# A pair mask with twelve single buffers and no GpSimd pass, X spilled tile by tile, a residual sum on ScalarE, and twelve DMA additions moved into the norm

## The chip, the cores and the metric

The kernel runs on one core of one Trainium2 chip. The time is device microseconds from start to end of one execution; lower is better. One core has TensorE (PE in the profile, PEld its weight loads), VectorE (DVE), ScalarE (ACT), GpSimd (POOL), SyncE (SP, here only an issuer of DMAs) and 16 DMA engines that all queues share.

## The reference

Four layers work on x, 1250 nodes by 512 features, and each adds its result to x:

```python
edge_index = jnp.stack([src, dst])                       # 20,000 edges
x = x + _L0_gnn_ref(_layernorm(x), src, dst, ...)        # messages over edges, segment sum, two small matmuls
x = x + _L0_ffn_ref(_layernorm(x)[None], ...)[0]         # inside: xn = norm(x)*gamma + beta; each node goes to one
                                                         # of 64 experts; it returns its own input x + y
x = x + _L1_gnn_ref(_layernorm(x), edge_index, ...)      # 4 blocks: conditional norm, sparse attention, MLP
x = x + _L1_ffn_ref(_layernorm(x)[None], ...)[0]         # ternary weights, SwiGLU
```

Since `_L0_ffn_ref` returns input plus y and its input is already a norm of x, the second line is x + (x - mean)·rstd + scale·y. The attention of a block:

```python
scores = jnp.einsum('ehd,ehd->eh', q[src], k[dst])
ex = jnp.exp(scores - smax[src])                         # softmax over the edges of one src
out = segment_sum(attn[:, :, None] * v[dst], src, num_segments=N)
```

## The kernel before

Nodes lie as P = 125 partitions by NT = 10 tiles, `T.X` is x in SBUF. A float32 matmul is three products of high and low fp32r halves; ACT writes a high half, DVE the low half as the difference.

The sparse attention is run as a dense one of 1250 by 1250 with an additive mask, the logarithm of how many edges a pair of nodes has, and about -1e30 where there is none. The counts are built in DRAM, in two arrays `pairs[0]` and `pairs[1]`, by 160 indirect DMAs of GpSimd that add (`pair_adds`). Each waits until the addition two before it has landed:

```python
if n >= 2:
    pool.wait_ge(T.pair_added[a], 16 * (n // 2))
nc.gpsimd.indirect_dma_start(pairs[a][:, :], ..., T.E.late_cnt[:, c:c + 1], None, compute_op=ALU.add)
```

The first 68 go among the edge work, 14 into the stage of the node update, and 78 into `experts`.

The program is a row of stages with a barrier between them, and within a stage each engine goes through its own list in program order; they wait for each other on semaphores. The stages that the change touches, with their place in the profiled execution:

- `expert_norm` (589.8 to 626.4 us): ACT writes z = (X - mean)·rstd tile by tile; GpSimd adds z to `T.X` (L733); DVE takes the statistics of z and makes xf from it (L760, L763); TensorE transposes xf and scores it.
- `route` (to 665.5) chooses an expert for each node.
- `experts` (to 955): weights come through `w_ring`; ACT makes spline tables (`tab`, L1228); at the end SP stores the result as `y_d` (L1063), and GpSimd, once all 78 additions have landed and y_d is stored, gathers y_d back in node order, ten tiles (L1075). DVE adds it to X (L1376) and takes statistics of X, and ACT writes the normed rows `first_rows`.
- `rows_stage("first", "qkv")` (955.7 to 1120.7): the conditional norm of the first block, then 24 units of TensorE work (12 of q, 12 of k, L1432: `order` in the code counts them), then V (from L1441). In the same stage the mask is built from the counts, tile by tile: two loads of 125x1250 float32 (0.625 MB each) into `pair_c` and `pair_m`, DVE adds them and takes the row maximum (`count`, L1890), DVE makes the cover of the empty pairs (L1896) and raises the counts to 1 (L1897), ACT takes the logarithm (L1779), GpSimd subtracts (L1642), SP stores the tile to `mask_d`. Tables say behind which unit each step stands:

```python
COUNT_AT = (6, 6, 7, 8, 9, 10, 12, 14, 16, 18)
COVER_AT = (6, 7, 8, 9, 10, 11, 13, 15, 17, 19)
LN_AT = (7, 8, 9, 10, 11, 12, 14, 16, 18, 20)
MASK_SET = (0, 1, 2, 3, 0, 1, 2, 3, 1, 3)
```

There are four sets of two buffers. A set's next load waits for the store of its last mask, and SP, which issues loads and stores in one order, stands at that wait. `wide` splits each of these transfers in two DMAs (lines L142 and L143). After unit 12 has begun, SP also loads the next weights in `late` (`cw`, `bvo`, `set_b_raw`) and waits for `cw`.

## Time and profile before

| | |
|---|---|
| median of 3 runs | 2891.27 us (2888.83 to 2891.71) |
| profiled execution, its own time | 2904.57 us |
| its span on the core | 2902.8 us |
| mean granted TensorE clock | 0.939 |
| busy: PE, DVE, ACT, POOL | 2523.5, 1878.7, 1376.8, 1175.7 us |
| DMA | 220.33 MB, 76 GB/s over the span |

TensorE is busy for 87% of the span, but that is a mean over stages with different limits. The stages of the change are those in which it is busy least. A time in the profile is counted from the span's start; "idle before" is how long the engine stood ahead of an instruction, and the name behind the arrow is what ended it. The profiled execution took 13.3 us longer than the median.

### The profile page before, as it was taken

How to read it: one execution, taken by the hardware profiler on the slowest of the kernel's cores; microseconds unless marked ns; L12 is line 12 of the kernel's file. 1: busy time of each engine (PE TensorE's matmuls, PEld its weight loads, DVE VectorE, ACT ScalarE, POOL GpSimd, SP SyncE). 2: the span in 40 equal slices, each digit the busy share in tenths (PEclk: the TensorE clock that was granted, in tenths of full speed). 3: DMA queues.
4: the chain of work that ended last, by engine and by line, in shares of the span. 5: the costliest groups of instructions: out<-in, count | busy, mean ns of one | idle time of the engine just before them, and what ended most of it. 6: DMA issues, size and time to landing. Idle time of an engine off the chain costs nothing. (4 is left out here: it accounts for less than half of the span.)

```text
span 2902.8 us, 38742 instructions
## 1 busy us (share of the span) xinstructions
PE 2523.5 (87%) x13585; PEld 2168.3 (75%) x13585; DVE 1878.7 (65%) x3535; ACT 1376.8 (47%) x2744; POOL 1175.7 (41%) x868
## 2 busy tenths in 40 slices
PE   3899999747775658999999999989989989998999
PEld 3687887546565547897887887878978878877997
DVE  2799999573641855777636766556776367677762
ACT  1566665421244524665435655445654356654431
POOL 2788888833776131226003234012261022363420
PEclk9999999868778779999999999999999999999999
DMA  8444344228444661102203011111022020131101
GB/s 249 87 82 89 75 83 90 19 95 276 112 115 125 180 192 55 36 18 70 69 20 87 18 54 43 61 53 35 18 56 76 25 79 27 33 93 34 55 12 35
DMA packets 171815, 220.33 MB, mean 76 GB/s; under 512 B 111530, under 2 KB 120165, under 8 KB 164204
## 3 DMA queue, kind: packets, MB, share of 16 engines
q1 hardware_dynamic: 84873, 189.35, 22.5%
q0 software_dynamic: 86752, 28.51, 5.9%
q8 instruction: 111, 1.82, 0.3%
q14 instruction: 79, 0.65, 0.1%
HBM read 177.10 MB, written 40.15 MB: 75 GB/s over the span
## 5 line engine op out<-in xcount | busy, mean ns | idle before, releaser
L2165 POOL TENSOR_SCALAR prob<-prob,rden,linked 125x1250 f32<-125x1250 f32 x160 | 223.6, 1398 | 855.9 <-DVE rden L2132 855.9
L580 POOL DMA_INDIRECT pairs<-late_cnt,late_idx x160 | 343.4, 2146 | 128.9 <-DMA pairs<-late_cnt,late_idx 85.0
L2083 ACT CAST prob_high<-ps 125x375 fp32r<-125x375 f32 (+1 forms) x480 | 230.9, 503 | 266.9 <-PE ps L2045 266.6
L2124 DVE CUSTOM_DVE_ANT_0 prob<-ps,mask 125x1250 f32<-125x1250 f32 x160 | 233.1, 1457 | 128.6 <-PE ps L2021 109.4
L2137 DVE TENSOR_TENSOR prob_low<-ps,prob_high 125x375 fp32r<-125x375 f32 (+1 forms) x480 | 269.8, 585 | 46.5 <-ACT prob_high L2083 46.5
L339 POOL DMA_INDIRECT Hg<-h_rows,dsti x160 | 230.5, 1441 | 123.0 <-issue 99.5
L2034 PE MATMUL ps<-ident,prob 125*125 125x125 f32 x1600 | 252.4, 273 | 17.2 <-POOL prob L2165 10.6
L2034 PEld LDWEIGHTS ps<-ident,prob 125*125 125x125 f32 x1600 | 232.4, 187 | 29.7 <-POOL prob L2165 22.9
L539 PE MATMUL ps<-onehot,mhi 125*128 125x512 f32 (+1 forms) x960 | 246.4, 365 | 5.5 <-DVE onehot L427 5.3
L539 PE MATMUL ps<-onehot,mlo 125*128 125x512 f32 (+1 forms) x960 | 239.7, 358 | 0.0
L2075 ACT ACTIVATE prob<-prob,top 125x1250 f32<-125x1250 f32 x160 | 214.7, 1342 | 44.9 <-DVE top L2124 35.8
L2045 PE MATMUL ps<-prob_high,v_high 125*128 125x376 f32 (+1 forms) x480 | 211.1, 440 | 4.7 <-ACT qT L2087 3.0
L2021 PE MATMUL ps<-k_high,q_high 128*125 128x512 f32 (+1 forms) x480 | 174.2, 363 | 26.2 <-DVE q_low L2113 18.9
L539 PEld LDWEIGHTS ps<-onehot,mhi 125*128 125x128 f32 x960 | 159.0, 191 | 42.2 <-issue 12.6
L539 PEld LDWEIGHTS ps<-onehot,mlo 125*128 125x128 f32 x960 | 158.0, 191 | 28.3
L2021 PE MATMUL ps<-k_low,q_high 128*125 128x512 f32 (+1 forms) x480 | 172.4, 359 | 0.0
L2021 PE MATMUL ps<-k_high,q_low 128*125 128x512 f32 (+1 forms) x480 | 171.6, 357 | 0.0
L2045 PE MATMUL ps<-prob_low,v_high 125*128 125x376 f32 (+1 forms) x480 | 169.1, 352 | 0.0
L2045 PE MATMUL ps<-prob_high,v_low 125*128 125x376 f32 (+1 forms) x480 | 169.0, 352 | 0.0
L427 DVE TENSOR_SCALAR onehot<-iota_n,srcf 125x1250 fp32r<-125x1250 int16 x120 | 120.4, 1025 | 26.0 <-PEq L72 13.8
L2310 POOL TENSOR_SCALAR neg<-raw,qsc 128x128 bf16<-128x128 f32 x132 | 78.7, 615 | 119.2 <-DVEq L2332 119.2
L2021 PEld LDWEIGHTS ps<-k_high,q_high 128*125 128x125 f32 x480 | 90.9, 189 | 47.9 <-DVE q_low L2113 20.6
(405 smaller groups left out, 5995.9 us busy)
## 6 DMA issues: line engine op xcount, KB each, us to landing
mask<-mask_d SPq DMA_DIRECT2D x40, 546.9 KB
sg_wd<-L_ffn_Wd SPq DMA_DIRECT2D x32, 512.0 KB, 6.7
w_ring<-L_ffn_Wd SPq DMA_DIRECT2D x16, 1024.0 KB, 14.3
w_ring<-L_ffn_Wu SPq DMA_DIRECT2D x16, 1024.0 KB, 6.1
pairs<-zeros POOLq DMA_DIRECT2D x18, 625.0 KB, 26.8
keyrow<-keys_d SPq DMA_DIRECT2D x40, 244.1 KB
kept<-g_d SPq DMA_DIRECT2D x40, 224.0 KB
g_d<-kept SPq DMA_DIRECT2D x30, 224.0 KB
```

Source lines behind the costliest of these rows:

```text
L339: nc.gpsimd.indirect_dma_start(Hg[:, g % 2, j, :, :].rearrange("p c f -> p (c f)"), None, h_rows[:, :], bass.IndirectOffsetOnAxis(dsti[:, ...
L427: v.tensor_scalar(onehot[:, j, :], T.iota_n[0:P, :], srcf[:, column(g, j):column(g, j) + 1], None, ALU.is_equal).then_inc(hot_ready, 1)
L539: ins = nc.tensor.matmul(agg_chunk(T, a, c), part[:, u, j, a * 128:(a + 1) * 128], onehot[:, j, n0:n0 + nn], start=first and k == 0 and c < 2,
L580: nc.gpsimd.indirect_dma_start(pairs[a][:, :], bass.IndirectOffsetOnAxis(T.E.late_idx[:, c:c + 1], 0), T.E.late_cnt[:, c:c + 1], None, com ...
L2021: ins = nc.tensor.matmul(S(u)[0:P, n0:n0 + nn], M.qr[x][:, b % 2, i * P:(i + 1) * P], M.k[y][:, h, n0:n0 + nn], start=n == 0, stop=n == 2)
L2034: ins = nc.tensor.transpose(T.ps[0:P, 3 + s % 4, i * P:(i + 1) * P], M.prob[:, (FIRST[b] + i) % RING, j * P:(j + 1) * P], T.ident[0:P, 0:P])
L2045: ins = nc.tensor.matmul(T.ps[:, 7, 0:w], M.v[x][:, j, h * DH:(h + 1) * DH], M.pt[y][:, s % 3, 0:w], start=j == 0 and n == 0, stop=j == NT ...
L2075: s.activation(M.prob[:, u % RING, :], M.prob[:, u % RING, :], ACT.Exp, bias=M.top[:, u % RING:u % RING + 1], scale=-1.0, accum_out=M.den[ ...
L2083: s.copy(M.pt[0][:, n % 3, 0:w], T.ps[0:P, 3 + n % 4, 0:w]).then_inc(high, 1)
L2124: v.tensor_tensor_reduce(M.prob[:, r, :], S(u)[0:P, 0:N], M.mask[:, it % MASKS, :], 1.0, 3.0e38, ALU.add, ALU.min, M.top[:, r:r + 1]).then ...
L2137: v.tensor_tensor(M.pt[1][:, n % 3, 0:w], T.ps[0:P, 3 + n % 4, 0:w], M.pt[0][:, n % 3, 0:w].bitcast(F32), ALU.subtract).then_inc(low, 1)
L2165: nc.gpsimd.tensor_scalar(M.prob[:, r, :], M.prob[:, r, :], M.rden[:, r:r + 1], T.linked[:, it:it + 1], ALU.mult, ALU.mult).then_inc(norme ...
```

## The change

Five edits, of which the first is the core.

1. The mask. Twelve single buffers, `pair_a` to `pair_m`, in place of four sets of two: a tile's two loads go where a buffer is free. L1896, L1897 and the GpSimd pass are gone. The logarithm gets a tiny bias (log(count + 1e-18)), a second pass of ACT makes the cover of it (Relu of -1e28·log - 1e28, which is zero for any count from 1 on), and DVE subtracts. The tables of places and SP's order are new.
2. X is spilled to `x_d` by SP tile by tile in `experts`, right behind each tile's addition, no more as one transfer in the rows stage.
3. The ten GpSimd passes X += z are gone. X becomes X·(1 + rstd) - mean·rstd on ACT, ten passes in `experts` behind the tiles of `turned_tile` and ahead of `tab`; DVE's addition L1376 waits for it. One small instruction more on DVE makes 1 + rstd.
4. Twelve of the additions go from `experts` to `expert_norm`.
5. Waits that guard buffers (ACT at unit 12 and in V, DVE in V) are adapted.

```diff
-LATE = (EARLY_ADDS, EARLY_ADDS + 14, ET)
+LATE = (EARLY_ADDS, EARLY_ADDS + 14, EARLY_ADDS + 26, ET)
...
                 @block.gpsimd
                 def _(pool):
-                    for t in range(NT):
-                        pool.wait_ge(z_ready, t + 1)
-                        nc.gpsimd.tensor_tensor(T.X[:, t, :], T.X[:, t, :], z[:, t, :], ALU.add).then_inc(z_added, 1)
+                    late_adds(pool, nc, T, pairs, 1)
 
...
-                    v.scalar_tensor_tensor(shift[:], T.mv[:, :, 0], -1.0, T.rstd[:], ALU.mult, ALU.mult).then_inc(stats_s, 1)
+                    v.tensor_scalar(R.gain[:], T.rstd[:], 1.0, None, ALU.add)
+                    v.scalar_tensor_tensor(R.shift[:], T.mv[:, :, 0], -1.0, T.rstd[:], ALU.mult, ALU.mult).then_inc(stats_s, 1)
...
+                    for t in range(NT):
+                        sp.wait_ge(added, t + 1)
+                        wide(sp, x_d[t * P:(t + 1) * P, :], T.X[:, t, :], T.spilled)
...
-                    late_adds(pool, nc, T, pairs, 1)
+                    late_adds(pool, nc, T, pairs, 2)
...
+                    for t in range(NT):
+                        s.activation(T.X[:, t, :], T.X[:, t, :], ACT.Identity, bias=R.shift[:, t:t + 1],
+                                     scale=R.gain[:, t:t + 1]).then_inc(x_summed, 1)
...
+                            dve.wait_ge(x_summed, t + 1)
...
+COUNT_AT = (3, 4, 5, 6, 8, 9, 12, 13, 15, 17)
+LOG_AT = (4, 5, 6, 7, 9, 10, 13, 14, 16, 18)
+CAP_AT = (5, 6, 8, 9, 10, 11, 14, 16, 18, 19)
+TINY, BIG = 1.0e-18, 1.0e28
...
                 if masks:
-                    load_pairs(0)
-                    load_pairs(1)
-                    wide(sp, x_d.rearrange("(t p) d -> p t d", p=P), T.X, T.spilled)
+                    for t in range(4):
+                        load_pairs(t)
+                    sp.wait_ge(T.spilled, 32 * NT)
+                    load_pairs(4)
+                    load_pairs(5)
                     wide(sp, g_d.rearrange("(t p) d -> p t d", p=P), M.first, T.spilled)
-                    sp.wait_ge(T.spilled, 64)
-                    load_pairs(2)
-                    load_pairs(3)
-                    store_mask(0)
-                    store_mask(1)
-                    load_pairs(4)
-                    store_mask(2)
-                    load_pairs(5)
-                    store_mask(3)
+                    for t in range(4):
+                        store_mask(t)
+                    sp.wait_ge(mask_out[0], 32)
                     load_pairs(6)
+                    store_mask(4)
+                    sp.wait_ge(mask_out[1], 32)
+                    load_pairs(7)
                 late(sp, cw_ready, cw_next, made, a_in, unit_made, v_in)
                 if masks:
-                    load_pairs(7)
-                    store_mask(4)
                     store_mask(5)
+                    sp.wait_ge(mask_out[2], 32)
                     load_pairs(8)
-                    store_mask(6)
-                    store_mask(7)
+                    sp.wait_ge(mask_out[3], 32)
+                    sp.wait_ge(mask_out[5], 32)
                     load_pairs(9)
-                    store_mask(8)
-                    store_mask(9)
-                    for k in range(4):
-                        sp.wait_ge(mask_out[k], 32 * MASK_SET.count(k))
+                    for t in range(6, NT):
+                        store_mask(t)
+                    for t in range(NT):
+                        sp.wait_ge(mask_out[t], 32)
...
                 if masks:
-                    for t in range(NT):
-                        c, m = M.pair_c[MASK_SET[t]], M.pair_m[MASK_SET[t]]
-                        pool.wait_ge(empty, t + 1)
-                        pool.wait_ge(logd, t + 1)
-                        nc.gpsimd.tensor_tensor(c[:], m[:], c[:], ALU.subtract).then_inc(mask_made, 1)
+                    nc.gpsimd.memset(M.tiny[:], TINY).then_inc(consts, 1)
+                    nc.gpsimd.memset(M.far[:], -BIG).then_inc(consts, 1)
...
                 def logarithm(t):
-                    act.wait_ge(floor, t + 1)
-                    s.activation(M.pair_c[MASK_SET[t]][:], M.pair_c[MASK_SET[t]][:], ACT.Ln).then_inc(logd, 1)
+                    if t == 0:
+                        act.wait_ge(consts, 2)
+                    act.wait_ge(counted, t + 1)
+                    s.activation(M.pair_c[t][:], M.pair_c[t][:], ACT.Ln, bias=M.tiny[0:P, :]).then_inc(logd, 1)
+                    act.wait_ge(logd, t + 1)
+                    s.activation(M.pair_m[t][:], M.pair_c[t][:], ACT.Relu, bias=M.far[0:P, :], scale=-BIG).then_inc(capped, 1)
...
-                def count(t):
-                    k = MASK_SET[t]
-                    dve.wait_ge(pair_in[k], 64 * (MASK_TURN[t] + 1))
-                    v.tensor_tensor_reduce(M.pair_c[k][:], M.pair_c[k][:], M.pair_m[k][:], 1.0, 0.0, ALU.add, ALU.max,
-                                           M.pair_top[:, t:t + 1]).then_inc(summed_up, 1)
-
-                def cover(t):
-                    k = MASK_SET[t]
-                    dve.wait_ge(summed_up, t + 1)
-                    v.tensor_scalar(M.pair_m[k][:], M.pair_c[k][:], 0.5, BIG, ALU.is_lt, ALU.mult).then_inc(empty, 1)
-                    v.tensor_scalar(M.pair_c[k][:], M.pair_c[k][:], 1.0, None, ALU.max).then_inc(floor, 1)
+                def masking(n):
+                    for t in range(NT) if masks else ():
+                        if n == COUNT_AT[t]:
+                            c = M.pair_c[t][:]
+                            dve.wait_ge(pair_in[t], 64)
+                            v.tensor_tensor_reduce(c, c, M.pair_m[t][:], 1.0, 0.0, ALU.add, ALU.max,
+                                                   M.pair_top[:, t:t + 1]).then_inc(counted, 1)
+                    for t in range(NT) if masks else ():
+                        if n == CAP_AT[t]:
+                            c = M.pair_c[t][:]
+                            dve.wait_ge(capped, t + 1)
+                            v.tensor_tensor(c, M.pair_m[t][:], c, ALU.subtract).then_inc(mask_made, 1)
```

What stands where, as the two programs list it. First ACT, in the first rows stage; before from what it takes of unit 3, after from unit 4 (`qT` is what it takes of a q unit, `y_high` the high half of a normed tile, `set_a_high` that of k's weights, `pair_c` a tile's counts). Before:

```order
L1769 ACTIVATE qT<-ps,bqk 128x500
L1751 CAST y_high<-ps 128x4x125
L1769 ACTIVATE qT<-ps,bqk 128x374 x2
L1751 CAST y_high<-ps 128x4x125
L1769 ACTIVATE qT<-ps,bqk 128x374 x2
L1779 ACT_TABLE_LOAD
L1779 ACTIVATE pair_c_88<-pair_c_88 125x1250
L1731 CAST set_a_high<-set_a_raw 128x512 x4
L1769 ACTIVATE qT<-ps,bqk 128x376
L1779 ACTIVATE pair_c_89<-pair_c_89 125x1250
```

After:

```order
L1771 ACTIVATE qT<-ps,bqk 128x374
L1784 ACT_TABLE_LOAD
L1784 ACTIVATE pair_a<-pair_a,tiny 125x1250
L1786 ACTIVATE pair_l<-pair_a,far 125x1250
L1771 ACTIVATE qT<-ps,bqk 128x374
L1753 CAST y_high<-ps 128x4x125
L1784 ACTIVATE pair_b<-pair_b,tiny 125x1250
L1786 ACTIVATE pair_m<-pair_b,far 125x1250
L1771 ACTIVATE qT<-ps,bqk 128x374
L1784 ACTIVATE pair_c<-pair_c,tiny 125x1250
L1786 ACTIVATE pair_k<-pair_c,far 125x1250
L1771 ACTIVATE qT<-ps,bqk 128x374
```

The first logarithm stands behind unit 4 in place of unit 7, each has a second pass behind it, and the split of the weights comes after four tiles instead of one.

SP in the same stage, at the three loads of `late` (`cw`, `bvo`, `set_b_raw`). Before, from the loads of tile 6 (into `pair_c_90` and `pair_m_94`) to the first half of a mask's store:

```order
L142 DMA pair_c_90<-pairs 112x1250
L143 DMA pair_c_90<-pairs 13x1250
L142 DMA pair_m_94<-pairs 112x1250
L143 DMA pair_m_94<-pairs 13x1250
L2183 DMA cw<-L_gnn_cond 17x1024 x3
L2201 DMA bvo<-L_gnn_bv 125x512
L2202 DMA set_b_raw<-L_gnn_wv 128x2048
L142 DMA pair_c_91<-pairs 112x1250
L143 DMA pair_c_91<-pairs 13x1250
L142 DMA pair_m_95<-pairs 112x1250
L143 DMA pair_m_95<-pairs 13x1250
L142 DMA mask_d<-pair_c_88 112x1250
```

After, from the loads of tile 6 (into `pair_j` and `pair_a`) on:

```order
L141 DMA pair_j<-pairs 112x1250
L142 DMA pair_j<-pairs 13x1250
L141 DMA pair_a<-pairs 112x1250
L142 DMA pair_a<-pairs 13x1250
L141 DMA mask_d<-pair_e 112x1250
L142 DMA mask_d<-pair_e 13x1250
L141 DMA pair_f<-pairs 112x1250
L142 DMA pair_f<-pairs 13x1250
L141 DMA pair_b<-pairs 112x1250
L142 DMA pair_b<-pairs 13x1250
L2203 DMA cw<-L_gnn_cond 17x1024 x3
L2221 DMA bvo<-L_gnn_bv 125x512
```

The store of mask 4 (`pair_e`) and the loads of tile 7 (`pair_f` and `pair_b`) have moved from behind the loads of `late` to ahead of them.

GpSimd from the node update to `route`. Before:

```order
L580 DMA pairs<-late_cnt,late_idx 1562628x1 x14
L611 UNCONDITIONAL_BRANCH
L72 ISA
L729 UNCONDITIONAL_BRANCH
L733 TENSOR_TENSOR X<-X,z 125x512 x10
L723 UNCONDITIONAL_BRANCH
L72 ISA
```

After:

```order
L579 DMA pairs<-late_cnt,late_idx 1562628x1 x14
L610 UNCONDITIONAL_BRANCH
L71 ISA
L727 UNCONDITIONAL_BRANCH
L579 DMA pairs<-late_cnt,late_idx 1562628x1 x12
L721 UNCONDITIONAL_BRANCH
L71 ISA
```

Twelve additions stand where the ten passes over X were; in `experts` the row of 78 additions ahead of the gathers has become one of 66.

## Rows read from the trace of the kernel before

**Rows 1.** Windows: stretch, length; PE, PEld, DVE, ACT, POOL busy; PEclk; DMA share; GB/s

```profile
589.80:626.40 36.60, 11.13 (x80) 9.87 (x80) 32.06 (x64) 17.22 (x36) 13.18 (x10) 0.62 0.04 14
...
912.00:958.00 46.00, 0.00 (x0) 0.00 (x0) 18.81 (x51) 13.75 (x24) 20.44 (x15) 0.54 0.45 122
...
1018.00:1089.60 71.60, 39.07 (x145) 34.34 (x146) 35.66 (x41) 17.81 (x24) 24.16 (x8) 0.74 0.65 190
```

**Rows 2.** Waits of PE from 957 to 1121: us in total, times, longest

```profile
PE ps L1432 <- DVE k_low L1884: 31.3, 5, 11.6
```

**Rows 3.** Waits of SP's queue in the same stretch

```profile
SPq L142 <- POOL pair_c L1642: 43.6, 7, 17.9
...
SPq L142 <- DMA cw<-L_gnn_cond: 12.8, 1, 12.8
```

**Rows 4.** Timeline of DVE, rows stage: start, us, what, idle before it

```profile
1007.02 7.83 DVE L1840 TENSOR_TENSOR set_a_low<-set_a_raw,set_a_high 128x512 fp32r<-128x512 f32 x4
...
1031.43 2.63 DVE L1890 CUSTOM_DVE_ANT_0 pair_c<-pair_c,pair_m 125x1250 f32<-125x1250 f32 x1 [2.92 <-DMA pair_m<-pairs]
...
1078.43 1.46 DVE L1890 CUSTOM_DVE_ANT_0 pair_c<-pair_c,pair_m 125x1250 f32<-125x1250 f32 x1 [7.14 <-DMA pair_m<-pairs]
```

**Rows 5.** Timeline of SP: issue of the loads of tiles 5 and 9

```profile
1022.06 1.14 SPq L142 DMA_DIRECT2D pair_c<-pairs  x1
...
1070.46 0.30 SPq L142 DMA_DIRECT2D pair_c<-pairs  x1
```

**Rows 6.** Instructions on the tile pair_c: ns min/median/max, first and last start

```profile
L1890 DVE CUSTOM_DVE_ANT_0 pair_c<-pair_c,pair_m x10: 1450/1461/2962, 999.8 to 1078.4; 125x1250 f32<-125x1250 f32 x10
L1896 DVE TENSOR_SCALAR pair_m<-pair_c x10: 796/806/3370, 1001.2 to 1080.3; 125x1250 f32<-125x1250 f32 x10
...
L1779 ACT ACTIVATE pair_c<-pair_c x10: 1237/1247/1255, 1004.5 to 1081.9; 125x1250 f32<-125x1250 f32 x10
L1642 POOL TENSOR_TENSOR pair_c<-pair_m,pair_c x10: 2819/2877/3879, 1005.9 to 1083.3; 125x1250 f32<-125x1250 f32 x10
```

**Rows 7.** Timeline of ACT: unit 4 and the table load ahead of the logarithms

```profile
996.01 0.57 ACT L1769 ACTIVATE qT<-ps,bqk 128x374 f32<-128x374 f32 x1 [1.49 <-PE ps L1432]
...
1003.23 1.28 ACT L1779 ACT_TABLE_LOAD   x1
```

**Rows 8.** Timeline of PE: the first product of V

```profile
1089.57 1.09 PE L1441 MATMUL ps<-set_b_high,y_high 128*125 128x512 f32 x4
```

**Rows 9.** Timeline of POOL: an addition amid weight loads, the twelfth last, the first gather

```profile
710.01 1.99 POOL L580 DMA_INDIRECT pairs<-late_cnt,late_idx  x1 [7.20 <-DMA pairs<-late_cnt,late_idx]
...
893.67 1.97 POOL L580 DMA_INDIRECT pairs<-late_cnt,late_idx  x1 [1.04 <-DMA pairs<-late_cnt,late_idx]
...
928.82 1.27 POOL L1075 DMA_INDIRECT w_ring<-y_d,r_slot  x1 [2.55 <-issue]
```

**Rows 10.** The ten stores of y_d, line L1063 of SP

```profile
L1063 SPq DMA_DIRECT2D y_d<-xs x10: 326/604/1043, 908.5 to 914.8; - x10
...
DMA to landing us min/median/max: 2.1/3.6/4.7
```

**Rows 11.** Timelines of expert_norm: ACT, POOL, DVE

```profile
597.80 7.16 ACT L800 ACTIVATE z<-X,en_shift,rstd 125x512 f32<-125x512 f32 x10 [0.72 <-DVE en_shift L747]
...
598.70 13.18 POOL L733 TENSOR_TENSOR X<-X,z 125x512 f32<-125x512 f32 x10 [13.54 <-ACT z L800]
...
607.27 3.49 DVE L760 SCALAR_TENSOR_TENSOR xf<-z,mv,gam 125x512 f32<-125x512 f32 x2
610.68 1.75 DVE L763 SCALAR_TENSOR_TENSOR xf<-xf,rstd,bet 125x512 f32<-125x512 f32 x1
612.35 0.74 DVE L760 SCALAR_TENSOR_TENSOR xf<-z,mv,gam 125x512 f32<-125x512 f32 x1
```

**Rows 12.** Waits of ACT from 665 to 915

```profile
ACT tab L1228 <- DMA sel<-L_ffn_splines: 16.2, 1, 16.2
```

More of the change, by code:

```diff
@@ L39 @@
 ZEROING = 16 * (-(-N // 128) + 1)
-BIG = 1.0e30
 class Stage:
@@ L707, with expert_norm @@
 NGRP = OVERS + NX // WG
-def expert_norm(nc, T, A, xf, sc, sgnT, sigs, pairs):
+def expert_norm(nc, T, A, xf, sc, sgnT, sigs, R, pairs):
     tsum = T.E.tsum
@@ L799, in _ @@
                     for t in range(NT):
-                        s.activation(z[:, t, :], T.X[:, t, :], ACT.Identity, bias=shift[:, t:t + 1],
+                        s.activation(z[:, t, :], T.X[:, t, :], ACT.Identity, bias=R.shift[:, t:t + 1],
                                      scale=T.rstd[:, t:t + 1]).then_inc(z_ready, 1)
@@ L1395, in expert_layer @@
         R.slot = sb("r_slot", [P, NT], I32); R.scale = sb("r_scale", [P, NT])
+        R.gain = sb("r_gain", [P, NT]); R.shift = sb("r_shift", [P, NT])
         R.ring = ctx.enter_context(nc.sbuf_tensor("w_ring", [128, RG, WG, D], F32, side="right"))
@@ L1404, in expert_layer @@
                 sigs = c3.enter_context(nc.sbuf_tensor("sigs", [128, KD, NX + NCL], BF16))
-                expert_norm(nc, T, A, xf, sc, sgnT, sigs, pairs)
+                expert_norm(nc, T, A, xf, sc, sgnT, sigs, R, pairs)
             route(nc, T, A, xf, sc, xs_d, R, pairs)
@@ L1805, in _ @@
                 take(4)
+                logarithms(4)
                 take(5)
                 high(NT - 1)
+                logarithms(5)
                 for n in range(6, len(order)):
                     take(n)
-                    for t in range(NT) if masks else ():
-                        if n == LN_AT[t]:
-                            logarithm(t)
+                    logarithms(n)
                     if n == 7 and three:
@@ L1826, in _ @@
                         if masks and t == 0:
-                            act.wait_ge(mask_out0, 64)
+                            act.wait_ge(mask_made, 7)
+                        if masks and t == 2:
+                            act.wait_ge(mask_made, 8)
                         if masks and t == 4:
-                            act.wait_ge(mask_out1, 96)
+                            act.wait_ge(mask_made, 9)
+                        if masks and t == 7:
+                            act.wait_ge(mask_made, 10)
                         s.copy(M.v[0][:, t, :], M.y[:, t % 4, :]).then_inc(v_top, 1)
@@ L1885, in finish @@
                                                M.k[0][:, f, n0:n0 + nn].bitcast(F32), ALU.add, ALU.subtract).then_inc(taken, 1)
[L1887 to L1897 removed]
+                def masking(n):
[5 more added lines that the diff above has]
+                                                   M.pair_top[:, t:t + 1]).then_inc(counted, 1)
+                    for t in range(NT) if masks else ():
+                        if n == CAP_AT[t]:
+                            c = M.pair_c[t][:]
+                            dve.wait_ge(capped, t + 1)
+                            v.tensor_tensor(c, M.pair_m[t][:], c, ALU.subtract).then_inc(mask_made, 1)
                 if source == "attn":
@@ L1920, in _ @@
                 low(NT - 2)
+                masking(3)
                 finish(4)
@@ L1923, in _ @@
                 low(NT - 1)
+                masking(4)
+                masking(5)
                 for n in range(6, len(order)):
                     finish(n)
-                    for t in range(NT) if masks else ():
-                        if n == COUNT_AT[t]:
-                            count(t)
-                        if n == COVER_AT[t]:
-                            cover(t)
+                    masking(n)
                     if n == 7 and three:
@@ L1949, in _ @@
                             if masks and t == 1:
-                                dve.wait_ge(mask_out2, 64)
+                                dve.wait_ge(mask_out[4], 32)
+                            if masks and t == 4:
+                                dve.wait_ge(mask_out[7], 32)
                             if masks and t == 6:
-                                dve.wait_ge(mask_out3, 96)
+                                dve.wait_ge(mask_out[9], 32)
+                            if masks and t == 8:
+                                dve.wait_ge(mask_out[8], 32)
                             v.tensor_tensor(M.v[1][:, t - 1, :], M.y[:, (t - 1) % 4, :], M.v[0][:, t - 1, :].bitcast(F32),
```

46 lines of the change are left out of this document (23 added, 23 removed).

## The prediction, made before the changed kernel ran

> **What bounds the kernel now.** The page of the profile says that TensorE is busy for 87% of the span, so a saving counts only where it stands. I read the windows by stage first. Three stretches that the change touches have TensorE far from full [rows 1]: `expert_norm` (11.1 us of 36.6, while DVE is busy for 32.1), the gather of the experts' result (nothing of 46.0) and the second half of the first rows stage (39.1 of 71.6, at a granted clock of 0.74). Then the waits: in that rows stage TensorE stands 31.3 us ahead of units of k for DVE, in five pieces [rows 2]. DVE runs its list in order, and the counts of the mask tiles stand in that list; in the timeline of DVE they wait for their loads [rows 4]. The loads are late because SP stands 43.6 us for GpSimd's masks and 12.8 us for `cw` [rows 3]: with four sets of buffers a load must follow a store. So the loop is load, DVE, ACT, GpSimd, store, next load. It takes from 1031.4, when tile 5 is counted, to 1078.4, when tile 9 is: 47.0 us for four tiles, 11.8 each, where its arithmetic is 1.46 + 2 x 0.81 on DVE, 1.25 on ACT and 2.88 on GpSimd [rows 6].
>
> **The mask.** Removed is 2.88 us of GpSimd and 2 x 0.81 of DVE per tile; added is one more ACT pass, which I price like the logarithm at 1.25, and one DVE pass with two inputs of the same size, at most the 1.46 of the count [rows 6]. The table load of 1.28 us [rows 7] stays a single one: the second function comes right behind the first ten times, and the new program lists one load ahead of the first logarithm. DVE is even, ACT pays 12.5 us more for ten tiles. What counts is when loads can start.
>
> The front of the stage first. ACT takes unit 4 until 996.6 and can then begin, with 1.28 for the table [rows 7] and 2.5 for the first tile. So the first tile is done at 1000.5. Unit 5 and the high half of tile 9 follow until 1002.1; DVE makes the low half and then the second count (1.46) until 1004.3; from there three tiles' passes (6 x 1.25) and what ACT takes of units 6 and 7 (2 x 0.57) with gaps make 9.0, so four tiles are done at 1013.4. Only then comes the split of k's weights, 2.1 us, so it ends at 1015.5, and DVE ends its halves at 1016.2. Before, DVE needed 7.83 us for these four instructions, from 1007.0 to 1014.9 [rows 4], beside a pass of GpSimd. Behind them DVE has a count and three subtractions, 5.8 us, until 1022. The first unit of k begins at about 1021 against 1018 before: this part gains nothing.
>
> From there the loads decide. SP issues tile 6 when mask 3 is made and mask 0 stored, at 1023; a load took 9.4 us from issue to use for tile 5 and 8.0 for tile 9 [rows 4, 5], so it is used at 1032.5. Tile 7's issue follows the store of mask 4, near 1029.5, its use 1039. The wait for `cw` ends at about 1040 (before at 1047.5; its 12.8 us [rows 3] begin earlier now). Tile 8 is used at 1050.5. Tile 9 needs the store of mask 5 landed, so it is issued at 1047.5 and used at 1056. From the use of tile 9 to V it was 1089.57 - 1078.43 = 11.1 us [rows 4, 8]; the new table puts that count one unit earlier and takes GpSimd out, so I take 12. V starts at 1068, **21.6 us** earlier. Bounds: the bytes still to move from 1023 are four tiles' loads (5.0 MB), some 1.5 MB of weights and three stores, 8.4 MB. At this stretch's mean of 190 GB/s [rows 1] that takes 44 us, with V 12 later at 1079 (10.6 saved). Without the stores, and at the rate that its share of 0.65 implies, 292 GB/s, it is 22 us, and with 11 behind it V is at 1056 (33.6 saved if nothing else waits). V's own steps and the attention keep their length.
>
> At one place a rule speaks against this: the Trainium skill, "ScalarE: Activation LUTs", section "Rules for kernel authors", wants relu and max on VectorE. By the rows the ACT pass costs 1.25 and a single-input DVE pass 0.81 [rows 6]; were the four early tiles' covers on DVE, ACT would reach the weights 5 us sooner and DVE later by 3.2, a gain of at most 1.8 us in a part where k's first unit waits for both.
>
> **The spill of X.** Its 2.5 MB went out inside the rows stage, ahead of the third tile's loads. At 0.29 MB per us that is 8.8 us of DMA in the stage's front, which is taken out; as the front is set by ACT now, I give it nothing. In `experts` it lies in a stretch where the DMA share is 0.45 and the rate 122 GB/s [rows 1], each tile behind its own addition. That cover holds unless the gathers slow down; without it, it costs up to 8.8.
>
> **The norm.** GpSimd's ten passes ran from 598.7 for 13.2 us, into DVE's work on xf: two instructions of L760 took 3.49 and one of L763 1.75, where the next took 0.74 [rows 11]. Three at an issue pace of 0.66 are 2.0, and they took 5.08: 3.1 us lost on DVE, which carries this stage. With GpSimd's passes gone they come back, less 0.15 for the one small instruction: **3.0 us**, bounds 0 and 3.1. The Trainium skill, "SBUF — State Buffer", section "Who interferes with whom", has a two-input DVE instruction contend with a GpSimd instruction that reads SBUF; here the trace agrees (3.49 for two against 0.74 for one). By that page DVE in its two-port modes also holds up the making of GpSimd's descriptors, which would stretch the twelve additions instead; that is the third rival below.
>
> The ten ACT passes over X in `experts` cost 7.2 us, like the ten over z [rows 11], and stand just ahead of the `tab` copy, which waits 16.2 us for its load [rows 12]. They are hidden; with a cover shorter than 7.2 they would cost the rest.
>
> **The twelve additions.** The gather began at 928.82 [rows 9], behind the last addition. Twelve fewer means that the row ends where the twelfth last began, 893.7 [rows 9], and then the gather waits for y_d: the stores are issued from 908.5 to 914.8 and land at most 4.7 us later [rows 10], so 919.5, and the gather starts at 919.8. That is **9.0 us**, bounds 6 (landing slower amid the spill's first pieces and the last additions) and 10 (median landing of 3.6). The rest, gathers, additions, spill and `first_rows`, keeps its length.
>
> **The sum.** 3.0 + 9.0 + 21.6 = 33.6 us. The profiled execution took 2904.57 us, so 2871.0 for its like; it stood 13.3 above the median of the runs, and I lay no part of that on these stages. Median: 2891.3 - 33.6 = **2857.7 us**.
>
> **Rivals.**
> 1. The loads stay bound. If DMA keeps to 190 GB/s, because stores and loads of the same stage cross, V starts at 1079 and the sum is 22.6: 2868.7; with the lower ends of norm and gather (0 and 6) 16.6 saved: 2874.7. For it: the share is only 0.65 although transfers are waiting [rows 1], and two waits for stores remain in SP's list. Against: there are twelve buffers, and three or four tiles can be under way. Chance 0.18.
> 2. The chain of SP is shorter than my walk, and only bytes count: V at 1056, sum 45.6, time 2845.7. For it: tiles 6 and 7 are now asked for ahead of the weights. Against: the wait for `cw` stands ahead of tile 8. Chance 0.13.
> 3. Slower: the twelve additions do not fit into `expert_norm`. The stage lasts 33.6 us after the saving, so each may take 2.8; they took about 2.3 in quiet stretches and 1.99 plus a wait of 7.2 amid the weight loads [rows 9]. If each took 7.5 there, the stage would end 56 us late, against the 33.6 won: 2914. It decides from about 5.6 each, where 12 x 2.8 more eats the sum. Against: the DMA share in this stage is 0.04 [rows 1], and the landing is what additions wait for; DVE's work there is two-input arithmetic and statistics, beside which GpSimd's passes finished within 13.2 us. Chance 0.04.
> 4. Nothing changes: TensorE's clock or the stage behind takes it all back. The next stage starts behind a barrier and has its own work in full, so a shift goes through to the end. Chance 0.03.
>
> **The numbers.** Mine has 0.62: 2848 to 2866 by itself. The range of 2844 to 2872 reaches over rival 2 and most of rival 1 and leaves out the rest. This kernel's runs spread by 0.1%, and 0.2%, 5.8 us, is about what a measurement can tell from no change. Faster by more: mine, rivals 1 and 2, 0.93; within: 0.03; slower: 0.04.
>
> **What would show it.** In `expert_norm`, xf instructions of 0.74 from the first on, the stage near 33.6 us, and additions at 2.3 us each. In `experts`, `tab` no later than now, the first gather behind y_d's landing and not behind an addition. In the rows stage, first logarithm near 997, k's first unit near 1021 and V near 1068 on the old scale (less the 12 us of earlier stages), TensorE's wait for DVE's k_low down from 31 to about 10 us. I am wrong if the additions in the norm wait for landings of 5 us or more, if the gathers of 1.5 us apart are held up by the spill, or if tile 9's use comes 20 us behind tile 8's because two stores hold its load.

## The result, and the profile after

The changed kernel takes 2881.55 us (median of 9 runs, 2873.22 to 2885.53), the kernel before 2891.47 (9 runs, 2888.83 to 2899.53). The ratio is 0.9956 with a 95% interval of 0.9943 to 0.9969: about 12.7 us faster (9 to 16.5), where 33.6 were forecast, and the time is above the range. The plain difference of the two medians is 9.9 us. The profiled execution took 2881.81 us, 22.8 less than that of before, so the two profiles show more than the runs do; where the rest lies is the first experiment.

Windows of the changed kernel, for the norm stage, the gather and the second half of the first rows stage; the columns are those of [rows 1]:

```profile
583.70:623.80 40.10, 11.13 (x80) 9.89 (x80) 29.04 (x65) 17.23 (x37) 32.10 (x13) 0.61 0.17 14
909.90:946.00 36.10, 0.92 (x9) 0.68 (x7) 19.14 (x51) 14.83 (x27) 13.84 (x10) 0.55 0.76 232
1009.50:1066.00 56.50, 34.92 (x150) 30.77 (x149) 23.52 (x31) 21.24 (x26) 0.00 (x0) 0.79 0.69 193
```

The norm stage is longer, 40.1 us against 36.6, though DVE is busy for 29.0 in place of 32.1; GpSimd is busy for 32.1. The rows stage is shorter, and its DMA rate is 193 GB/s, much as before (190). What the engines wait for in that stage, from 944 to 1066 or a little beyond, first PE, then SP, then DVE:

```profile
PE ps L1437 <- DVE k_low L1900: 21.5, 4, 14.0
...
SPq L141 <- DMA cw<-L_gnn_cond: 13.4, 1, 13.4
...
DVE pair_h L1908 <- DMA pair_c<-pairs: 14.5, 1, 14.5
DVE pair_j L1908 <- DMA pair_a<-pairs: 6.6, 1, 6.6
DVE pair_f L1908 <- DMA pair_b<-pairs: 5.4, 1, 5.4
```

TensorE still stands 21.5 us ahead of units of k (31.3 before, [rows 2]), 14.0 in one piece. DVE stands 14.5 us for tile 8, whose loads (`pair_h`, `pair_c`) SP could not issue before its 13.4 us for `cw` were over. The timelines of SP, DVE and PE give the times:

```profile
1036.49 1.16 SPq L141 DMA_DIRECT2D pair_h<-pairs  x1
...
1047.19 1.46 DVE L1908 CUSTOM_DVE_ANT_0 pair_h<-pair_h,pair_c 125x1250 f32<-125x1250 f32 x1 [14.51 <-DMA pair_c<-pairs]
...
1064.13 1.09 PE L1446 MATMUL ps<-set_b_high,y_high 128*125 128x512 f32 x4
```

Load 8 is issued at 1036.49 and used at 1047.19; V starts at 1064.13.

In the norm stage, the timelines of POOL and DVE:

```profile
604.10 2.34 POOL L579 DMA_INDIRECT pairs<-late_cnt,late_idx  x1 [0.30 <-issue]
606.74 9.64 POOL L579 DMA_INDIRECT pairs<-late_cnt,late_idx  x1 [0.30 <-issue]
616.68 1.96 POOL L579 DMA_INDIRECT pairs<-late_cnt,late_idx  x1 [0.30 <-issue]
...
601.19 1.41 DVE L757 SCALAR_TENSOR_TENSOR xf<-z,mv,gam 125x512 f32<-125x512 f32 x2
602.53 0.74 DVE L760 SCALAR_TENSOR_TENSOR xf<-xf,rstd,bet 125x512 f32<-125x512 f32 x1
...
613.79 0.74 DVE L762 SCALAR_TENSOR_TENSOR xf<-xf,rstd,bet 125x512 f32<-125x512 f32 x1
```

DVE's work on xf runs at 0.66 us a step from the first instruction on, as forecast, and ends at 614.53. But the tenth addition takes 9.64 us, where eleven take 1.96 to 2.37, and the last ends at 620.92. GpSimd's list is the last to end in this stage, 6.39 us behind DVE's row.

At the gather the releaser has changed from the additions to the stores of y_d, as forecast:

```profile
916.95 1.27 POOL L1075 DMA_INDIRECT w_ring<-y_d,r_slot  x1 [29.77 <-DMA y_d<-xs]
```

### The profile page after: what moved, and what is told of

Same layout as the page of the kernel before. It is cut to its first block and busy times, and to the rows that moved or that the text cites. A ratio compares the mean times of both kernels' runs of the same rounds, so it can differ in the third digit from the quotient of the medians.

```text
span 2880.0 us, 38762 instructions
## 1 busy us (share of the span) xinstructions
PE 2520.4 (88%) x13585; PEld 2166.2 (75%) x13585; DVE 1861.9 (65%) x3526; ACT 1396.8 (49%) x2764; POOL 1139.5 (40%) x850
## 5 line engine op out<-in xcount | busy, mean ns | idle before, releaser
L579 POOL DMA_INDIRECT pairs<-late_cnt,late_idx x160 | 351.1, 2195 | 125.5 <-DMA pairs<-late_cnt,late_idx 75.7
L2144 DVE CUSTOM_DVE_ANT_0 prob<-ps,mask 125x1250 f32<-125x1250 f32 x160 | 233.0, 1456 | 130.1 <-PE ps L2041 109.1
L538 PEld LDWEIGHTS ps<-onehot,mhi 125*128 125x128 f32 x960 | 158.4, 191 | 42.6 <-issue 13.4
L426 DVE TENSOR_SCALAR onehot<-iota_n,srcf 125x1250 fp32r<-125x1250 int16 x120 | 121.0, 1030 | 24.3 <-PEq L71 12.1
```

What stands on the lines that cost most here:

```text
L538: ins = nc.tensor.matmul(agg_chunk(T, a, c), part[:, u, j, a * 128:(a + 1) * 128], onehot[:, j, n0:n0 + nn], start=first and k == 0 and c < 2,
L579: nc.gpsimd.indirect_dma_start(pairs[a][:, :], bass.IndirectOffsetOnAxis(T.E.late_idx[:, c:c + 1], 0), T.E.late_cnt[:, c:c + 1], None, com ...
L2144: v.tensor_tensor_reduce(M.prob[:, r, :], S(u)[0:P, 0:N], M.mask[:, it % MASKS, :], 1.0, 3.0e38, ALU.add, ALU.min, M.top[:, r:r + 1]).then ...
```

## The experiments

Places in each profile are counted from the start of its own norm stage (ScalarE's first instruction there, `tsg`), since what lies ahead of it varied by up to 8 us between executions of unchanged code. Lengths in us: the norm stage to GpSimd's first instruction in `route`; the norm's start to the first gather; the first product of the conditional norm to V. The ratio is to the kernel before in runs of the same chip; times of different chips are compared by it, one thousandth being 2.9 us.

| kernel | norm stage | norm to gather | conditional norm to V | ratio, 95% interval |
|---|---|---|---|---|
| before, as shown | 36.7 | 339.0 | 131.5 | |
| before again | 38.0 | 336.3 | 130.1 | 1.0006 (0.9996 to 1.0016) |
| changed | 40.1 | 333.3 | 118.0 | 0.9956 (0.9943 to 0.9969) |
| additions back | 33.7 | 336.6 | 118.8 | 0.9948 (0.9934 to 0.9962) |
| wait for cw last | 40.1 | 330.7 | 119.4 | 0.9952 (0.9938 to 0.9967) |
| mask alone | 36.9 | 333.6 | 119.1 | 0.9961 (0.9948 to 0.9975) |
| eight additions | 33.8 | 325.2 | 118.4 | 0.9940 (0.9922 to 0.9958) |
| cw spread | 40.2 | 332.4 | 110.2 | 0.9932 (0.9916 to 0.9947) |
| spread, wait last | 40.2 | 332.3 | 109.1 | 0.9928 (0.9910 to 0.9945) |
| all three | 34.0 | 326.4 | 109.4 | 0.9903 (0.9887 to 0.9920) |
| six behind std | 42.1 | 332.0 | 116.9 | one run |
| spill whole | 40.5 | 329.6 | 117.8 | 0.9943 (0.9927 to 0.9958) |
| cover on DVE | 33.7 | 327.3 | 108.7 | 0.9903 (0.9885 to 0.9921) |

**The kernel before again**, with no edit.

> The kernel before once more, with its profile, as a control: how much of a difference is chance, and where the profiled execution of before (2904.57 us, 13.3 above the median) spent its extra time. Theory 1: the extra 13 us lie in the stretches that the change touches (last additions ahead of the gather, loads and masks of the first rows stage), so that a profile with a time near 2891 shows the first gather about 4 us and V about 10 us earlier than 928.8 and 1089.6. Theory 2: they lie elsewhere (edge phase or attention), gather and V stay within 3 us of those places when counted from the start of the expert stage. The ratio should be 1.000 within 0.002.

Its profiled execution took 2899.57 us. The stage from the conditional norm to V is within 1.4 us of the profile shown ahead (130.1 against 131.5). The gather is not:

```profile
911.09 1.96 POOL L580 DMA_INDIRECT pairs<-late_cnt,late_idx  x1 [2.04 <-DMA pairs<-late_cnt,late_idx]
920.32 1.27 POOL L1075 DMA_INDIRECT w_ring<-y_d,r_slot  x1 [7.27 <-DMA pairs<-late_cnt,late_idx]
```

It starts at 920.32, 8.5 us earlier than in [rows 9], and V at 1079.39, 10.2 earlier than in [rows 8]. Of these 10.2, 5.8 lie ahead of the norm, in work that no edit touches, 2.7 between the norm's start and the gather, and 1.4 in the rows stage. Neither theory holds as it was put. Theory 1 had the whole difference in the stretches of the change, and the larger part lies ahead of them. Theory 2 had gather and V within 3 us of their places counted from the start of the expert stage, and since this norm stage was 1.3 us longer, they come 3.9 and 5.6 us earlier from there. What stays of theory 1 is that the gather's place is a matter of when the last additions land. Some 5 us come back behind V: the whole is 5.0 us shorter. Against this second profile the changed kernel is 17.8 us shorter: 12.1 in conditional norm to V, 3.0 between the norm's start and the gather, 0.3 ahead of the norm, 2.5 behind V.

**Mask alone.** The changed kernel with GpSimd's X += z back, no sum on ScalarE, all 78 additions in `experts`; the spill tile by tile stays. The places that count:

```diff
-LATE = (EARLY_ADDS, EARLY_ADDS + 14, EARLY_ADDS + 26, ET)
+LATE = (EARLY_ADDS, EARLY_ADDS + 14, ET)
...
-                    late_adds(pool, nc, T, pairs, 1)
+                    for t in range(NT):
+                        pool.wait_ge(z_ready, t + 1)
+                        nc.gpsimd.tensor_tensor(T.X[:, t, :], T.X[:, t, :], z[:, t, :], ALU.add).then_inc(z_added, 1)
```

> The kernel before with the mask's part and the tile-by-tile spill alone: GpSimd adds X += z in the norm again, no sum on ScalarE, no additions in the norm. Theory 1: nearly the whole gain is the mask's: time 8 to 12 us below before, and the norm and the additions are worth nothing. Theory 2: mask and additions give about half each: time 4 to 7 us below before.

The ratio is 0.9961, 11.3 us below before; 0.0005 from the changed kernel, inside both intervals. Theory 1: the mask is the measured gain, and the other edits together are worth nothing that the time can tell (the intervals leave some 5 us either way).

**The additions back** in `experts`, the sum of X still on ScalarE:

```diff
-LATE = (EARLY_ADDS, EARLY_ADDS + 14, EARLY_ADDS + 26, ET)
+LATE = (EARLY_ADDS, EARLY_ADDS + 14, EARLY_ADDS + 14, ET)
```

> The changed kernel with the twelve additions back among those of the expert stage. Theory 1: in the norm they only lengthen it (one took 9.64 us beside DVE's work), and the experts' first products wait for weights anyway, so nothing is won or lost there; but the gather waits again for the last addition, 8 to 10 us later. Norm stage 6 us shorter, the experts' products at the same place within 1.5 us, gather 5 to 10 us later, time 5 to 10 us above the changed kernel. Theory 2: the row of additions ends before y_d is stored even with 78 (the profiled execution of before was unlucky); then the gather stays within 2 us and the time is the changed kernel's within 2.

The norm stage falls from 40.1 to 33.7 us. It was 36.7 before, 38.0 in the second profile of before and 36.9 with the mask alone, so the passes of GpSimd were worth 3.0 to 4.3 us, 3.0 by the forecast, and the twelve additions cost 6.4. Then the gather waits for the last addition again (ended 916.78, gather at 919.38, though the stores of y_d began at 898.29), 3.3 us later from the norm's start, where 5 to 10 were expected. The two cancel: 0.9948 against 0.9956. The expected 5 to 10 us in the time did not come either, and the experts were not held at one place by their weights: the first store of their result came 8.4 us earlier from the norm's start (315.5 in place of 323.9).

**Eight additions** in the norm and 70 in `experts`:

```diff
-LATE = (EARLY_ADDS, EARLY_ADDS + 14, EARLY_ADDS + 26, ET)
+LATE = (EARLY_ADDS, EARLY_ADDS + 14, EARLY_ADDS + 22, ET)
```

> The changed kernel with eight additions in the norm and 70 in the expert stage (12 and 66). In the profiles of two kernels the tenth of the twelve took 9.64 us, beside DVE's row of work on xf, and the norm waited for it. Theory 1: with eight the last is issued ahead of that, the norm is 6 to 7 us shorter, the experts end 5 to 9 us earlier, and with 70 the additions are landed by then: gather near 909 to 912 in place of 917, time 4 to 8 us below the changed kernel. Theory 2: what is won in the norm is lost again at the gather, since the row of additions ends only near 917 whatever is ahead of it: time within 2 us of the changed kernel.

All eight are short; the view of their line in the norm stage (ns min/median/max, first and last start):

```profile
L579 POOL DMA_INDIRECT pairs<-late_cnt,late_idx x8: 1964/1968/1974, 582.9 to 599.7; - x8
```

The gather still waits for y_d alone, in the timeline of POOL:

```profile
907.34 1.27 POOL L1075 DMA_INDIRECT w_ring<-y_d,r_slot  x1 [20.65 <-DMA y_d<-xs]
```

Norm to gather is 325.2, 8.1 us less than in the profile of the changed kernel, and 4.4 to 7.2 less than in the four others with twelve additions there (329.6 to 332.4). By the ratios the time is 4.6 us lower, and their intervals overlap, so by itself the time leaves it open. Within the trace theory 1 holds.

**Six additions behind the second standard deviation**, 72 in `experts`: GpSimd waits until DVE is about to begin on xf.

```diff
-LATE = (EARLY_ADDS, EARLY_ADDS + 14, EARLY_ADDS + 26, ET)
+LATE = (EARLY_ADDS, EARLY_ADDS + 14, EARLY_ADDS + 20, ET)
...
+                    pool.wait_ge(std_s, 2)
                     late_adds(pool, nc, T, pairs, 1)
```

> The changed kernel with six additions in the norm (and 72 in the expert stage), and GpSimd waiting in the norm until ScalarE has made the second standard deviation, so that the first of the six is issued as DVE begins its row of two-input work on xf. A look at why the tenth addition took 9.6 to 10.3 us while the eighth and ninth, beside the same work, took 2.3 to 2.4. Theory 1 (DVE's row holds an addition up, from some 5 us into the row on): one of the six, the third or so, begins within the row and ends 1.9 to 2.0 us behind the row's end. Theory 2 (it is the tenth of a row of additions that must wait, whatever DVE does): all six take 2.0 to 2.4 us.

The timeline of POOL, and the first and last step of DVE's row:

```profile
602.98 1.96 POOL L579 DMA_INDIRECT pairs<-late_cnt,late_idx  x1 [20.49 <-ACT std L805]
605.25 2.30 POOL L579 DMA_INDIRECT pairs<-late_cnt,late_idx  x1 [0.30 <-issue]
607.86 10.29 POOL L579 DMA_INDIRECT pairs<-late_cnt,late_idx  x1 [0.31 <-issue]
618.45 1.97 POOL L579 DMA_INDIRECT pairs<-late_cnt,late_idx  x1 [0.30 <-issue]
...
602.96 1.41 DVE L758 SCALAR_TENSOR_TENSOR xf<-z,mv,gam 125x512 f32<-125x512 f32 x2
...
615.56 0.75 DVE L763 SCALAR_TENSOR_TENSOR xf<-xf,rstd,bet 125x512 f32<-125x512 f32 x1
```

Now the third is held: it ends at 618.15, 1.84 us behind the end of DVE's row (616.31). So it is not the tenth of a row of additions, but the one that begins some 5 us into DVE's row. That DVE's row is what holds it is not separated by this run: the row stands at the same place of the norm stage in both kernels (it ends 30.9 us behind the stage's start), and TensorE and ScalarE work on the tiles of xf beside it. TensorE's last product there ends within 0.05 us of the held addition, in this kernel and in the changed one. What lets the first two pass beside the same instructions was not tried and stays open too.

**The wait for cw last.** SP's `wait_ge(cw_next, 48)` moved from the end of `late` to behind the last mask.

> The changed kernel with SP's wait for the landing of cw moved from ahead of the loads of tiles 8 and 9 to the end of its list. Theory 1 (this wait is what made the mask's term too large): load 8 is issued near 1023 in place of 1036.5, used near 1034 in place of 1047.2, V 8 to 12 us earlier, time 7 to 11 us below the changed kernel. Theory 2 (the DMA engines are the limit, rival 1): load 8 is issued earlier but lands no more than 3 us earlier, and the time is the changed kernel's within 3 us.

Load 8 was issued at 1023.72 instead of 1036.49 and used at 1048.18 instead of 1047.19. Nothing was won, theory 1 fell. The figures of theory 2 came true, but not its reason for the last part of the wait: the DMA share is 0.98 or more from 1015 to 1035, and then it falls while load 8 has still not landed; stretches of 5 us:

```profile
1030.00:1035.00 5.00, 3.80 (x21) 3.21 (x20) 1.18 (x2) 2.20 (x3) 0.00 (x0) 1.00 1.00 245
1035.00:1040.00 5.00, 0.00 (x0) 0.00 (x0) 0.00 (x0) 0.00 (x0) 0.00 (x0) 0.77 0.26 75
1040.00:1045.00 5.00, 0.00 (x0) 0.00 (x0) 0.00 (x0) 0.00 (x0) 0.00 (x0) 0.50 0.07 27
```

From 1040 to 1045 every engine of the core waits, and the DMA share is 0.07, about one engine of 16. The packets of the trace tell what moves there; they carry no engine's number, so that it is one engine is read from this share and from their single file. The 51 packets of 4096 bytes, which are the three loads of `cw` (17 rows each), start one behind another from 1025.2 to 1037.8. Then come 25 packets of 2048 bytes (a fifth of `bvo`'s 125 rows), eight of 8192 (its part of the weights), seven of 5000 (its part of the store of mask 5) and only then, by the order of issue, load 8's. Mask 5's store ended near 1044.5, and tile 9's load was waiting for it.

**cw spread.** Each of those loads as 16 rows and 1 row, the waits counted accordingly, nothing else. The function that is edited loads `cw` for the later blocks too, but from V to the end of the program this kernel took 1813.2 us, and the others 1811.4 to 1818.4, so the gain is not there:

```diff
-                sp.dma_start(T.cw[r:r + CH + 1, :, :].rearrange("p j d -> p (j d)"), one(par(f"cond{k}", L))).then_inc(cw_in, 16)
+                to, row = T.cw[r:r + CH + 1, :, :].rearrange("p j d -> p (j d)"), one(par(f"cond{k}", L))
+                sp.dma_start(to[0:CH, :], row[0:CH, :]).then_inc(cw_in, 16)
+                sp.dma_start(to[CH:CH + 1, :], row[CH:CH + 1, :]).then_inc(cw_in, 16)
```

> The changed kernel with each of the three loads of cw (17 rows of 4096 bytes) issued as 16 rows and 1 row; nothing else. In the trace the 51 packets of 4096 bytes ran one behind another for 12.6 us, as on one of the 16 DMA engines, and what was behind them there came last. Theory 1 (one laden engine sets the pace of the loads behind cw): SP's wait for cw falls from 13.4 to 6 to 9 us, the load of tile 8 is used 5 to 8 us earlier, V likewise, time 4 to 8 us below the changed kernel. Theory 2 (all engines are equally full there): the wait stays within 2 us, and so does the time.

From the waits of SP:

```profile
SPq L141 <- DMA cw<-L_gnn_cond: 7.5, 1, 7.5
```

From the timelines of DVE and PE, the count of tile 8 and the first product of V:

```profile
1039.18 1.46 DVE L1908 CUSTOM_DVE_ANT_0 pair_h<-pair_h,pair_c 125x1250 f32<-125x1250 f32 x1 [7.41 <-DMA pair_c<-pairs]
...
1056.14 1.09 PE L1446 MATMUL ps<-set_b_high,y_high 128*125 128x512 f32 x4
```

The 51 packets start within 4.9 us in place of 9.9, the wait is 7.5 in place of 13.4, and conditional norm to V 110.2 in place of 118.0, at the same bytes. By the ratios the time is 6.9 below the changed kernel's, with intervals that just overlap; the stage's length tells the two apart (110.2 against 116.9 to 119.4). Theory 1. In the changed kernel the DMA share had fallen in the same way behind `cw`, and now the engines are full through that stretch; first the changed kernel, then this one:

```profile
1030.00:1035.00 5.00, 5.00 (x23) 4.93 (x21) 1.36 (x2) 2.48 (x3) 0.00 (x0) 0.69 0.08 32
...
1010.00:1040.00 30.00, 17.56 (x65) 14.02 (x63) 9.39 (x12) 9.31 (x11) 0.00 (x0) 0.82 0.99 265
```

**Spread, and the wait last**: both, and `bvo` as 112 and 13 rows.

> As the last, and the wait for cw at the end of SP's list (alone it brought nothing), and the load of bvo (125 rows) issued as 112 and 13 rows. Theory 1: now load 8 goes out behind the weights near 1023 and lands within 9 to 12 us of it, V 10 to 14 us earlier than in the changed kernel, time 9 to 13 us below it. Theory 2: no more than the spread of cw alone brings.

109.1 and 0.9928, 1.1 us and 0.0004 from the last. Theory 2: once the laden engine is gone, the wait costs at most that 1.1 us, for the engines are already full (0.99 from 1010 to 1040) while SP waits.

**All three**: the last one with eight additions.

> The last one and eight additions in the norm together. Theory 1: the two add up, 13 to 20 us below the changed kernel. Theory 2 (both meet the same limit): no more than the larger of the two alone.

2866.97 us, ratio 0.9903: 28.0 us below before and, by the ratios, 15.3 below the changed kernel, with intervals clear of each other. Theory 1: both terms are there, 109.4 and 326.4. This version beats both kernels.

**X spilled whole** in the rows stage, behind the loads of tile 3, in the changed kernel.

> The changed kernel with X spilled as one transfer inside the rows stage again, behind the loads of tile 3. Theory 1 (as predicted: in the stage's front ScalarE sets the pace, the 2.5 MB are hidden either way): V stays within 2 us of its place counted from the stage's start, time within 2 us of the changed kernel. Theory 2: the transfer is ahead of the loads of tiles 4 and 5 and holds them up, V up to 8.8 us later, time 4 to 9 us above it.

Conditional norm to V is 117.8 (118.0): theory 1 for the stage. The ratio is 0.9943 (0.9956), 3.8 us lower where 2 was the bound, with intervals that overlap for most of their length: where the spill stands makes no difference that shows.

**The cover on DVE**, in the kernel of all three:

```diff
-                            v.tensor_tensor(c, M.pair_m[t][:], c, ALU.subtract).then_inc(mask_made, 1)
+                            v.tensor_scalar(M.pair_m[t][:], c, -BIG, -BIG, ALU.mult, ALU.add).then_inc(capped, 1)
+                            dve.wait_ge(capped, t + 1)
+                            v.scalar_tensor_tensor(c, M.pair_m[t][:], 0.0, c, ALU.max, ALU.subtract).then_inc(mask_made, 1)
```

> The kernel with cw and bvo spread, the wait for cw last and eight additions in the norm, and in it the cover of the mask made by DVE (one tensor_scalar, its maximum with zero inside the subtraction) in place of ScalarE's second pass. Theory 1 (ScalarE sets the front of the rows stage): it reaches the split of k's weights 5 us sooner, k's first unit 2 to 5 us earlier, and everything behind follows, time 2 to 5 us below that kernel. Theory 2 (DVE's list is as full as ScalarE's there): k's first unit within 1 us, the time within 2 us or a little worse, since DVE pays 8 us more in the stage.

TensorE's waits in the rows stage, in the kernel of all three and then in this one:

```profile
PE ps L1437 <- DVE k_low L1901: 12.3, 3, 5.6
...
PE ps L1437 <- ACT qT L1772: 7.6, 4, 3.5
```

```profile
PE ps L1437 <- DVE k_low L1899: 14.1, 4, 5.8
...
PE ps L1437 <- ACT qT L1772: 3.6, 3, 2.0
```

TensorE's wait for ScalarE falls by 4.0, its wait for DVE grows by 1.8. Counted from the conditional norm, k's first unit comes 3.7 us earlier (58.4 in place of 62.1), V 0.7, and the median is the same (2866.87): theory 1 for the front, and nothing for the time. Behind the front the loads decide: tile 8 is counted only 0.8 us earlier (91.3 in place of 92.1 behind the conditional norm), so an earlier front is waited away.

## Why the prediction was wrong

The direction was right, and TensorE's wait for DVE's counts was the place. The size was off in three steps, of which the first is the largest.

**The mask, 21.6 us forecast, 12.5 measured.** The stage from conditional norm to V took 131.5 and 130.1 us in the two profiles of before and 116.9 to 119.4, in the mean 118.3, in the seven of the changed mask with `cw` as it was. The walk up to the wait for `cw` came out well: first table load 38.6 us behind the stage's first product (996.6 - 958.1 = 38.5 forecast), load 6 issued at 63.9 (64.9 forecast), tile 7 used at 81.0 (80.9 forecast). The step that failed is "The wait for `cw` ends at about 1040": 81.9 behind the stage's start, and measured 89.6 (SP goes on at 1035.68). I let the 12.8 us of [rows 3] shrink to the time of a load among others. They are not a queue's length in general but one DMA engine's: the loads of `cw` ran on one. Tile 8 and tile 9 followed, 8.7 and 8.4 us late. With `cw` spread the rest of the walk comes out: load 8 issued at 82.1, tile 8 used at 93.3 (92.4 forecast), tile 9 at 98.5 (97.9), and the stage took 110.2 us, where the forecast (1068 - 958.1) was 109.9. The shown cause is thus the distribution of `cw`, not the moment of SP's wait, which alone changed nothing.

The Trainium skill, "DMA: Bandwidth & Descriptors", section "Why a DMA increments its semaphore by 16 and not by 1", has the number of engines be the largest one up to 16 that divides the slowest dimension of both sides, so 17 rows go to one and 125 to five. The trace agrees: 51 packets in single file, and 25 of `bvo`'s 125 rows behind them. I had not weighed it.

Rival 1 gave nearly this place of V (1079 on the old scale; 958.1 + 118.0 = 1076.1 measured), but for another reason. It let a mean of 190 GB/s be the limit. The rate was 193 all the same in the changed kernel, and 225 over the same work with `cw` spread: the mean was low in part because 15 engines had nothing to do behind the one (32 GB/s from 1030 to 1035). Rival 1 is right in this, that with `cw` spread the engines are full from 1010 to 1040, but at 265 GB/s. The window of the kernel with cw spread over the same units:

```profile
1009.50:1058.00 48.50, 34.74 (x148) 30.55 (x147) 23.10 (x31) 20.84 (x26) 0.00 (x0) 0.82 0.80 225
```

**The norm, 3.0 us forecast, 3.4 lost** (2.1 against the second profile of before). The passes of GpSimd cost what was forecast or little more (33.7 without passes and additions, against 36.7, 36.9 and 38.0 with the passes; DVE's row on xf ends 30.9 us behind the stage's start in place of 33.9, which is the 3.0). But the additions were costed at their quiet pace of 2.3 us; one of them took 9.64, and the stage ended behind it. That is the mechanism of rival 3, at a tenth of its price. I had argued against it from the DMA share, that is from their landing; it was GpSimd's issuing of one of them that took long, beside DVE's row. The Trainium skill, "SBUF — State Buffer", section "Who interferes with whom", tells of descriptors held up by DVE's two-port modes, and takes it, as an inference, that two-input instructions do not. Here one addition was held beside a row of twenty two-input instructions in each of the six profiles with additions that far into the row, and ended 1.84 to 1.85 us behind it. That speaks against the inference, as far as the row can be told from what else ran beside it.

**The gather, 9.0 us forecast; norm and gather together 12.0 forecast and about 4.6 measured.** The mechanism was right: it began behind y_d's landing, 9.4 us after the first store was issued (11.3 forecast from 908.54 to 919.8), where it began 20.3 and 16.3 us after that store in the two profiles of before. The gather's own term is thus 6.9 to 10.9 us. But the 6.4 of the additions had been spent in the norm, and 928.82 was itself a late gather, a matter of when the last additions landed: three profiles with all 78 additions in `experts` and the passes in the norm have norm to gather at 339.0, 336.3 and 333.6 (mean 336.3), and one pair of profiles, taken alone, can show from nothing to 6 us. The five with twelve additions in the norm from its start have 329.6 to 333.3 (mean 331.7), the three with eight 325.2 to 327.3 (mean 326.3): 10.0 us for both terms, against 12.0 forecast.

**The profile's own 13.3 us.** I laid no part of them on these stages. The second profile was 5.0 us shorter, with 8.5 fewer ahead of the gather and 5.8 of these ahead of the norm. They are no part of what the change removes, and yet are in the difference of the first two profiles, 22.8 us, which looks much better than the 12.7 of the ratio. Where the rest of the 13.3 lay is open: no profile of a run at the median was taken.

**What held.** ScalarE's sum of X: the wait ahead of `tab` fell from 16.2 to 9.8 us, and `tab` starts 66.8 to 69.3 us behind the norm stage in the ten profiles with this sum, 67.0 to 67.4 in the three without, on the average 1 us later:

```profile
ACT tab L1231 <- DMA sel<-L_ffn_splines: 9.8, 1, 9.8
```

The spill was free in either place as far as the noise lets show. DVE's steps on xf took 0.66 from the first on. One table load remained. The second pass of ScalarE cost 1.34 each and not 1.25, like the logarithm with a bias, 1.8 us over all ten tiles together. That the front gains nothing was right (k's first unit 62.3 us behind the stage's first product, before 60.1, forecast 62.9), though TensorE's wait for DVE fell from 31.3 to 21.5 and not to about 10, and moving the cover to DVE, the rule that I had weighed there, brought the front 3.7 us forward, more than my 1.8, and 0.7 at V.

## What to carry to other kernels

Where transfers wait in a queue while the mean DMA share is well below one, look at which rows each DMA moves: three small loads of 17 rows left the other engines nearly idle for 5 us and more behind them, and cutting each into 16 and 1 gave 7.8 us more where the rebuilt mask had given 12.5. Moving a wait is worth nothing if what it waits for is behind the same laden engine anyway.

Work that is moved to an idle engine must be costed beside its new neighbours: eight additions fitted in the norm for nothing, and one more that was held made the stage 6.4 us longer. And a place read from one execution is one draw: a second profile of the kernel before would have taken 8.5 us off the gather's place.

## What the hardware showed that I had not expected

The three loads of 17 rows of 4096 bytes took 9.9 us from the first packet's start to the last one's in the changed kernel and 12.6 with SP's wait moved, and 4.9 to 5.6 as 16 and 1 rows. GpSimd's indirect DMA, 1.96 to 2.39 us to issue otherwise in the norm stage and at most 3.41 elsewhere in these profiles, took 9.64 to 10.30 when it began 4.9 to 5.5 us into a row of DVE's two-input instructions, and ended 1.84 to 1.85 us behind the row's end, whichever in the order of additions it was. ScalarE's logarithm of 125x1250 took 1.25 us without a bias operand and 1.34 with one.
